# Two transformer layers on eight cores: the projections of half the context and of the memory move from a block ahead of the attention into it

### Which function is being tuned?

```python
def attention_0(x, wq, wk, wv, wo, lq1, lk1, lq2, lk2):       # differential, causal
    lam = exp(sum(lq1 * lk1)) - exp(sum(lq2 * lk2)) + 0.8
    q, k = x @ wq.T, x @ wk.T        # 8 heads x 2 halves x 16, each half RMS-normed
    v = x @ wv.T                     # 8 heads x 32
    y = causal(q1, k1, v) - lam * causal(q2, k2, v)
    return y @ wo.T * 0.2

def retrieval(hidden, memory, ...):  # memory: 256 rows of 128, 8 heads of 128
    Q = layernorm(hidden, g_state, b_state) @ Wq.T
    mn = layernorm(memory, g_mem, b_mem)
    K, V, xi = mn @ Wk.T, mn @ Wv.T, Q
    for _ in range(3):
        xi = entmax15(xi @ K.T * exp(log_beta)) @ V
    return xi @ Wo.T

x = x + attention_0(_layernorm(x), ...)
x = x + silu_ffn(_layernorm(x), w_gate, w_up, w_down)                   # 256 -> 1024 -> 256
x = x + retrieval(_layernorm(x), memory, ...)
x = x + silu_ffn(_layernorm(x), lut[gate_idx], lut[up_idx], lut[down_idx])   # 256 -> 688 -> 256
```

### What does the change do?

`prepare` becomes a class `Context` whose steps are methods. They stand in the engines' lists as stream p, in the order of `CONTEXT_ORDER`; the block of their own, the barrier and the giving back of semaphores are gone. The core's own tokens (group 2) are projected right after the first two pairs; the first scores wait for two pairs of keys and values and for the queries. The other two pairs and the memory stand between attention steps, and the first feed-forward waits for all of them (`await_all`). The roots of the key and query norms are computed on GpSimd by a power of -0.5 (before: square root on ScalarE, reciprocal on VectorE). The tensors of the context no longer share memory with those of the attention. The loads have another order: the core's tokens and the mask earlier, the first feed-forward's weights ahead of the later index tables. Some semaphores of the later stages are merged.

```diff
-            sp.dma_start(mem_x[:, :, :], io["memory"]...)
-            g.lut.load_table(sp, io)
-            g.lut.load_inputs(sp, io, 0)
...
+        pair(0)
+        pair(1)
+        sp.dma_start(g.X[:, :, :], io["x_own"]...).then_inc(self.own_loaded, DMA)
+        pair(2)
+        sp.dma_start(self.mask_f[:, :], io["hidden_keys"]).then_inc(self.mask_loaded, DMA)
+        pair(3)
+        sp.dma_start(self.mem_x[:, :, :], io["memory"]...).then_inc(self.mem_loaded, DMA)
+        g.lut.load_table(sp, io)
+        sp.dma_start(self.m_wk[:, :], io["Wk"]).then_inc(self.w_loaded["m_wk"], DMA)
+        g.lut.load_inputs(sp, io, 0)
+        sp.dma_start(self.m_wv[:, :], io["Wv"]).then_inc(self.w_loaded["m_wv"], DMA)
+        sp.dma_start(g.w_o[:, :, :], io["wo"]...).then_inc(g.wo_loaded, DMA)
+        for n in ("gate", "up", "down"):
+            sp.dma_start(g.w0[n][:, :, :], ...).then_inc(g.w0_loaded, DMA)
+        g.lut.load_inputs(sp, io, 1)
+        g.lut.load_outputs(sp, io, g.filled)
...
-                act.activation(root[:, p, :], sumsq[:, p, :], ACT.Sqrt, bias=rms_eps[:, :], scale=1.0 / HALF)\
-                   .then_inc(root_ready, 1)
...
+    def pool_root(self, pool, i):
+        pool.wait_ge(self.sumsq_ready, i + 1)
+        pool.tensor_scalar(self.mean_sq[:, i, :], self.sumsq[:, i, :], 1.0 / HALF, RMS_EPS, ALU.mult, ALU.add).then_inc(self.mean_sq_ready, 1)
+        pool.wait_ge(self.mean_sq_ready, i + 1)
+        pool.tensor_tensor(self.rroot[:, i, :], self.mean_sq[:, i, :], self.neg_half[:, :], ALU.pow).then_inc(self.rroot_ready, 1)
...
+    def await_ready(self, engine, t):
+        engine.wait_ge(self.kT_taken, self.PAIRS if t else 2)
+        engine.wait_ge(self.v_taken, self.PAIRS if t else 2)
+        if t == 0:
+            engine.wait_ge(self.qT_taken, GROUPS)
+            engine.wait_ge(self.masks_ready, 3)
...
     def pe_scores(self, pe, t, grp, n):
         g, ps = self.g, self.ps
         self.await_slot(pe, ("attn_scores", t, grp, n))
+        if grp == 0 and n == 0:
+            g.context.await_ready(pe, t)
...
 INTERLEAVED = {
     "pe":
-        "a*20 x0 a x0 a x0*4 a*2 x0*2 a x0 a*2 x0 a*2 r0 a r0*2 a r0 a r0*2 x1*10 r1*6 r0*10 r1*10 r0*10 r1*10 r0*6 x0*2 r1*6 "
...
+        "p*12 a p*2 a*2 p*4 a*2 p a p*4 a*4 p*2 a p*2 a*2 p a p a*5 x0 a x0 a x0*2 a x0*2 a x0*2 a*2 x0 a*2 x0 a*2 r0 a r0*2 a "
...
     "act":
-        "a*2 l a*2 l*3 a*3 l*4 a*3 l*2 a l*2 x0 a*2 x0*2 l*4 x0*2 a*2 l*4 a x0 a r0 a l*2 r0*2 l r0 x1 r0*2 l x1*2 r0*4 x1*2 "
...
+        "p*14 a*2 p*5 a*2 p*2 l*4 p a p*2 a*2 l*4 a p*2 a p a p l*3 a l x0 a x0*2 a l x0 l*3 x0 a*2 l*4 a x0 a r0 a l r0*3 l*2 "
...
     "dve":
-        "l*4 a l*4 a l*4 a x0*2 l*3 x0 l x0 a l x0 l x0 l*2 x0*3 l*3 a l r0*2 a x1 r0 x1 r0*7 l x1*2 r0*4 x1 r0 x1 r0 x1*2 r0*2 "
...
+        "p*12 l p*5 l p*5 l p l p l*2 p a l*4 p a p l*4 a x0*2 l*3 x0 l x0 a x0 l*2 x0 l*2 x0*3 l*3 a l r0*2 a x1 r0*2 x1 r0*6 "
...
     "pool":
-        "l*11 x0 l*7 x0 l*5 x1 l r0*4 x1 r0*4 r1*4 l*3 r0*2 r1*2 r0*2 r1*2 l r0*4 r1*8 r0*4 r1*2 r0*2 r1*2 r0*2 r1*4 x0 x1",
+        "p*8 l*6 p l*2 p*2 l*11 x0 l*7 x0 l*6 x1 r0*4 x1 r0*4 r1*4 l*2 r0*2 r1*2 r0*2 r1*2 l*2 r0*4 r1*8 r0*4 r1*2 r0*2 r1*2 "
...
+CONTEXT_ORDER = {
+    "pe":
+        "turn 0, rows 0, turn 1, values 0, rows 1, turn 2, turn_keys 0, rows 2, values 1, turn_keys 1, turn_queries 0, "
+        "turn_queries 1, turn 3, rows 3, values 3, turn 4, turn_keys 3, rows 4, values 4, turn 5, turn_keys 4, memory 0, "
+        "memory 1, memory 2, memory 3, memory 4, memory 5, memory 6, memory 7",
...
-    prepare(nc, io, mem, g, ps)
-    give_back_semaphores(nc, free)
-    main_stages(nc, io, stages, stages, second, g, ps, out)
+    main_stages(nc, io, attention, context, work, second, g, ps, out)
```

More of the change, by code:

```diff
@@ L49 @@
 LUT = 16
+ATTENTION_BYTES = 25 * 1024 + 128
 TILE_BANKS = ((5, 6, 7), (4, 0, 1, 2, 3))
@@ L71, in take @@
         return t
-def give_back_semaphores(nc, free):
-    nc.clear_and_free_semaphores([n for n in sorted(free) if n not in nc.free_semaphores])
-    nc.all_engine_barrier()
 def width(t, kt):
@@ L525, in __init__ @@
         sem = nc.alloc_semaphore
-        self.idx_zeroed, self.table_loaded, self.delta_ready = sem("idx_zeroed"), sem("lut_table_loaded"), sem("lut_delta_ready")
+        self.table_loaded, self.delta_ready = sem("lut_table_loaded"), sem("lut_delta_ready")
         self.gate_loaded, self.up_loaded, self.down_loaded = sem("gate_idx_loaded"), sem("up_idx_loaded"), sem("down_idx_loaded")
@@ L537, in leaf_of, with zero @@
         return self.leaf[k][:, :] if k else self.out[:, n * self.PIECE:(n + 1) * self.PIECE]
-    def zero(self, pool):
-        pool.memset(self.idx[:, self.ALL - C:], 0).then_inc(self.idx_zeroed, 1)
+    def zero(self, pool, filled):
+        pool.memset(self.idx[:, self.ALL - C:], 0).then_inc(filled, 1)
     def load_table(self, sp, io):
@@ L549, in load_inputs, with load_outputs @@
                      io[name].rearrange("(k p) n -> p k n", p=P)).then_inc(loaded, DMA)
-    def load_outputs(self, sp, io):
+    def load_outputs(self, sp, io, filled):
         full = HID1 // P * P
@@ L555, in load_outputs @@
           .then_inc(self.down_loaded, DMA)
-        sp.wait_ge(self.idx_zeroed, 1)
+        sp.wait_ge(filled, 3)
         sp.dma_start(down[0:HID1 - full, F1 - 1, :], io["down_idx"][full:HID1, :]).then_inc(self.down_loaded, DMA)
@@ L593, in act_leaf, with on_pool @@
            .then_inc(self.leaf_by_act, 1)
-    def on_pool(self, n):
-        return self.LEAVES if n < self.EARLY else self.LEAVES // 2
+    @classmethod
+    def on_pool(cls, n):
+        return cls.LEAVES if n < cls.EARLY else cls.LEAVES // 2
     def dve_pick(self, dve, n, k):
@@ L693, in pe_values @@
         if number == 0:
-            pe.wait_ge(g.ones_set, 1)
+            pe.wait_ge(g.filled, 2)
         if n == 0 and (t or grp):
@@ L737, in dve_turn @@
         dve.wait_ge(self.maps_done, n + 1)
+        if n == 0:
+            dve.wait_ge(self.g.context.lambda_step, 5)
         halves = self.y_maps[:, :, :].rearrange("p (b s j) d -> p b s (j d)", s=2, j=self.PAIR)
@@ L790, in __init__ @@
         sem = lambda n: nc.alloc_semaphore(f"{name}_{n}")
-        self.stats_done, self.aggr_done, self.rstd_step, self.normed = sem("stats_done"), sem("aggr_done"), sem("rstd_step"), sem("normed")
+        self.moments_step, self.rstd_step, self.normed = sem("moments_step"), sem("rstd_step"), sem("normed")
         self.turned, self.norm_T_ready, self.full, self.gate_ready = sem("turned"), sem("norm_T_ready"), sem("full"), sem("gate_ready")
@@ L810, in dve_moments @@
         dve.wait_ge(self.before, 1)
-        dve.bn_stats(self.stats[:, :], X).then_inc(self.stats_done, 1)
-        dve.wait_ge(self.stats_done, 1)
-        dve.bn_aggr(self.mean_var[:, :], self.stats[:, :]).then_inc(self.aggr_done, 1)
+        self.g.context.await_all(dve)
+        dve.bn_stats(self.stats[:, :], X).then_inc(self.moments_step, 1)
+        dve.wait_ge(self.moments_step, 1)
+        dve.bn_aggr(self.mean_var[:, :], self.stats[:, :]).then_inc(self.moments_step, 1)
     def pool_rstd(self, pool):
-        pool.wait_ge(self.aggr_done, 1)
+        pool.wait_ge(self.moments_step, 2)
         pool.tensor_tensor(self.rstd[:, 0:1], self.mean_var[:, 1:2], self.g.eps[:, :], ALU.add).then_inc(self.rstd_step, 1)
@@ L895, in __init__ @@
         sem = lambda n: nc.alloc_semaphore(f"{name}_{n}")
-        self.x_stats_done, self.aggr_done, self.rstd_step, self.normed = sem("x_stats_done"), sem("aggr_done"), sem("rstd_step"), sem("normed")
+        self.moments_step, self.rstd_step, self.normed = sem("moments_step"), sem("rstd_step"), sem("normed")
         self.hid_full, self.hid_ready = sem("hid_full"), sem("hid_ready")
@@ L902, in dve_moments @@
         dve.wait_ge(self.before, 1)
-        dve.bn_stats(self.x_stats[:, :], self.g.X[:, self.t, :]).then_inc(self.x_stats_done, 1)
-        dve.wait_ge(self.x_stats_done, 1)
-        dve.bn_aggr(self.mean_var[:, :], self.x_stats[:, :]).then_inc(self.aggr_done, 1)
+        dve.bn_stats(self.x_stats[:, :], self.g.X[:, self.t, :]).then_inc(self.moments_step, 1)
+        dve.wait_ge(self.moments_step, 1)
+        dve.bn_aggr(self.mean_var[:, :], self.x_stats[:, :]).then_inc(self.moments_step, 1)
     def pool_rstd(self, pool):
         var, power, (spread, rstd) = self.mean_var[:, 1:2], self.g.power[:, :], [x[:, :] for x in self.rv]
-        pool.wait_ge(self.aggr_done, 1)
+        pool.wait_ge(self.moments_step, 2)
         pool.tensor_scalar(spread, var, 1.0 + LN_EPS, LN_EPS * LN_EPS, ALU.mult, ALU.add).then_inc(self.rstd_step, 1)
@@ L928, in act_hidden @@
         act.wait_ge(self.hid_full, 1)
-        act.wait_ge(self.g.state_loaded, 2 * DMA)
+        act.wait_ge(self.g.r_loaded, 4 * DMA)
         for kc in range(KC):
@@ L976, in __init__ @@
         self.xi_full, self.xi_ready = sem("xi_full"), sem("xi_ready")
```

(148 more changed lines are left out.)

680 lines of the change are left out of this document (316 added, 364 removed), and 16 rows, old and new, of tables (CONTEXT_ORDER, INTERLEAVED).

### What did one profiled run look like?

How to read it: one execution, slowest core, us unless ns; L and a number is a source line. 1 busy time by engine, 2 the same in 40 slices (tenths; PEclk the granted TensorE clock), 3 DMA queues, 4 the chain that set the end, 5 groups by cost and what they waited for, 6 DMA issues and landing times.

```text
span 278.5 us, 4203 instructions; the slowest of 8 cores (271.1 to 278.5 us)
## 1 busy us (share of the span) xinstructions
PE 204.1 (73%) x1422; PEld 167.9 (60%) x1422; DVE 194.7 (70%) x512; ACT 183.2 (66%) x379; POOL 66.5 (24%) x172
## 2 busy tenths in 40 slices
PE   7699994976999989795899100887617800899996
PEld 7578853644469759594888000866407700899884
DVE  1466686265839779898898999698996999660311
ACT  2145483356377963796579999788888899982110
POOL 5411280404050450522310243412111112120100
PEclk9799996567699999999599755797965965699999
DMA  5659943600000000000000000000000000000000
GB/s 140 175 178 313 315 166 102 204 2 0 0 2 0 2 0 4 0 2 0 1 0 1 0 0 0 2 0 2 2 0 0 0 0 1 2 1 0 2 19 19
DMA packets 9061, 11.57 MB, mean 42 GB/s; under 512 B 1824, under 2 KB 7504, under 8 KB 9040
## 3 DMA queue, kind: packets, MB, share of 16 engines
q1 hardware_dynamic: 7504, 10.45, 11.8%
q10 hardware_dynamic: 1536, 0.86, 1.2%
HBM read 11.04 MB, written 0.26 MB: 41 GB/s over the span
## 4 chain that ended last, share of the span: by engine, by line
PE 33%; DVE 26%; ACT 16%; POOL 6%; issue 3%; DVEq 0%
DVE r_stats L1110 11%; ACT r_over L1091 10%; PE banks L704 5%; PE banks L674 4%; PE banks L848 4%; PE banks L1040 4%; PE banks L1160 3%; PE banks L871 3%; DVE r_top L1065 3%; PE banks L1056 3%; DVE lut_leaf L611 3%; PE banks L941 2%; DVE idx L611 2%; POOL r_nt L1151 2%; ACT probs L687 1%
## 5 line engine op out<-in xcount | busy, mean ns | idle before, releaser
L1091 ACT ACTIVATE r_over<-r_scores,r_nt 128x256 f32<-128x256 f32 x180 | 74.8, 505 | 17.0 <-POOL r_nt L1151 15.0
L1110 DVE BATCH_NORM_STATS2 r_stats<-r_over 128x6 f32<-128x512 f32 x72 | 47.0, 688 | 10.5 <-ACT r_over L1091 9.1
L1160 PE MATMUL banks<-ident,r_over 128*128 128x128 f32 x96 | 17.4, 349 | 43.2 <-ACT r_over L1091 41.3
L1160 PEld LDWEIGHTS banks<-ident,r_over 128*128 128x128 f32 x96 | 14.9, 181 | 45.7 <-issue 42.8
L687 ACT ACTIVATE probs<-banks 128x1792 f32<-128x1792 f32 (+2 forms) x12 | 17.4, 1450 | 18.8 <-PE banks L678 13.7
L1056 PE MATMUL banks<-r_K,r_xi 128*128 128x256 f32 x96 | 23.0, 386 | 6.9 <-ACT r_scores L1081 4.5
L1138 POOL TENSOR_TENSOR r_s_sq<-r_s 128x8 f32<-128x8 f32 x24 | 4.8, 198 | 93.8 <-DVE r_s L1122 93.8
L1040 PE MATMUL banks<-r_scores,r_V 128*128 128x128 f32 x192 | 25.4, 294 | 0.9 <-ACT r_scores L1166 0.9
L1040 PEld LDWEIGHTS banks<-r_scores,r_V 128*128 128x128 f32 x192 | 24.8, 212 | 1.5 <-ACT r_scores L1166 1.2
L1056 PEld LDWEIGHTS banks<-r_K,r_xi 128*128 128x128 f32 x96 | 17.4, 190 | 10.8 <-issue 5.3
L704 PE MATMUL banks<-probs,V 128*64 128x256 f32 (+3 forms) x192 | 22.8, 391 | 0.0
(11 more groups left out here) (140 smaller groups left out, 381.6 us busy)
## 6 DMA issues: line engine op xcount, KB each, us to landing
x_ctx<-in_x_ctx SPq DMA_DIRECT2D x4, 256.0 KB, 7.3
w_gate<-in_w_gate SPq DMA_DIRECT2D x1, 1024.0 KB, 11.6
w_up<-in_w_up SPq DMA_DIRECT2D x1, 1024.0 KB, 13.1
w_down<-in_w_down SPq DMA_DIRECT2D x1, 1024.0 KB, 15.7
r_wq<-in_Wq SPq DMA_DIRECT2D x1, 1024.0 KB, 6.8
r_wo<-in_Wo SPq DMA_DIRECT2D x1, 1024.0 KB, 10.8
idx<-in_gate_idx SPq DMA_DIRECT2D x1, 688.0 KB, 17.1
idx<-in_up_idx SPq DMA_DIRECT2D x1, 688.0 KB, 10.3
```

The lines of the kernel that those rows point to most:

```text
L1091: act.activation(self.over[:, h, :], self.S[:, h, :], ACT.Relu, bias=self.vec["nt"][:, h:h + 1]).then_inc(self.act_relu, 1)
L1110: dve.bn_stats(self.stats[:, h:h + 2, :].rearrange("p a b -> p (a b)"), over[:, h:h + 2, :].rearrange("p a b -> p b a")).then_inc(self.sta ...
L1160: last = pe.transpose(self.ps[:, self.bank(*use), (h % 2 * MC + c) * P:(h % 2 * MC + c + 1) * P], self.over[:, h, c * P:(c + 1) * P], self ...
```

### How fast was the old version?

| what | value |
| --- | --- |
| time, median of 3 runs (lowest to highest) | 279.94 us (279.61 to 280.45) |
| time of the profiled execution | 280.34 us |
| span of its slowest core (all cores) | 278.5 us (271.1 to 278.5) |
| busy: TensorE, VectorE, ScalarE, GpSimd | 204.1, 194.7, 183.2, 66.5 us |
| first instruction of the attention | 44 us |
| first tile's attention added to x | 80 us |
| DMA | 11.57 MB, nearly all in the first 55 us |

### What did the forecast say?

The prediction took TensorE to bound the stretch changed, and VectorE and ScalarE the retrieval from 104 us. Filled idle time (6 us) plus a higher clock (3 us) made about 9 us off: 271 us, range 264 to 277.5.

### What happened to the run time?

Change in run time: +7.4%.

The changed kernel took 300.75 us (299.47 to 302.15, four runs), against 280.19 us for the kernel before in the same comparison: a ratio of 1.0738, 95% interval 1.0682 to 1.0793. It is slower by 7.4%. The profiled execution took 299.47 us, with a span of 297.7 us on its slowest core.

What follows compares the result with a forecast made beforehand.

Steps and rivals of the forecast that it cites:

- The root's move to GpSimd and the load order shift little: In the context's preparation: computing the norms' roots on GpSimd and reordering the loads would change the time little; no size given.
- The first scores at about 26 us: At the start of the first tile's attention: with the queries moved ahead, scores start 18 us earlier than 44.08 us.
- The gain of nine microseconds, six of 10.3 us of TensorE's idle time and three by the clock: From 21 to 80 us: projections fill about 6 us of TensorE's idle time; a higher clock gives 3 us.
- the 0.67: TensorE's granted clock in the 36 us after the barrier, where it was busy 28.48 us; about 19 at full clock.
- the fill: From 21 to 80 us: projections take up six or so of TensorE's 10.3 us of idle time.
- That a shift of the retrieval's start passes to the end: From 104 us: retrieval, bound by VectorE and ScalarE, is unchanged, so a shift of its start reaches the end.
- The strongest way to the other side: First tile's attention: in-order lists hold back exponentials, and late index work delays the second tile; about 284 us, slower 0.08.

### Why was the prediction wrong?

**The main cause.** The changed kernel took 300.75 us instead of 280.19 because the roots of the key and query norms went to GpSimd, where one power of 128x32 takes 5.4 us. Before, a square root on ScalarE (0.32 us) and a reciprocal on VectorE (0.35 us) did it. With the roots put back and all else as changed the kernel took 276.89 us, 0.980 of the kernel before; with nothing but the roots moved in the kernel before it took 300.65 us, 1.067. Both sides of the cause are shown.

**"The root's move to GpSimd and the load order shift little": this step failed.** It had no term in the sum. The trace of the kernel before had rows of the same operation, GpSimd's power of the token norms, over two columns and over one:

```profile
28.38 0.69 POOL L210 TENSOR_TENSOR p_rstd<-p_rstd,p_power 128x2 f32<-128x2 f32 x1
...
81.12 0.55 POOL L819 TENSOR_TENSOR ffn_rstd<-ffn_rstd,power 128x1 f32<-128x1 f32 x1
```

They differ by 0.14 us for one column. For the 32 columns of the new power that makes an estimate of about 5 us, and 5.43 us was measured. Each root stands between the sums of squares of one group of tokens (a pair of 128-row tiles) and the division by its norms. That stretch went from 0.94 to 5.96 us, 5.0 us longer, and TensorE's transposes of the divided keys and queries stood still behind it. These waits make 20.5 of the 31.0 us that TensorE was idle up to the end of the first tile's attention; before, it was idle 14.9 us there in all. Three of the five roots lie ahead of the first scores and two inside the first tile's attention.

The Trainium skill, in "GPSIMD Engine Reference", opening section, calls GpSimd the wrong choice for ordinary elementwise arithmetic, with VectorE roughly twice as fast. The direction agrees, but here the power took 5.43 us against 0.35 us for VectorE's reciprocal of the same shape, far more than twice.

The loads, the other half of that sentence, were off too. The changed kernel lets ScalarE issue ten loads before its first work, which began at 14.19 us on the slowest core, though the transposes that it reads had ended at 8.54. Moving the seven small ones to SyncE, with the roots left on GpSimd, brought 6.0 us (294.73 us).

**The first scores at about 26 us: missed through the same step.** They came at 45.4 us. With the roots put back they came at 30.9, and with the seven small loads taken off ScalarE as well at 27.4. So the order of the new lists allows about what was forecast; the price of one operation took it away.

**The gain of nine microseconds, six of 10.3 us of TensorE's idle time and three by the clock: never reached, and divided otherwise.** With the roots put back, the first tile's attention ended 7.1 us earlier than in the kernel before (72.9 against 80 us), on the slowest core of each run. TensorE was idle 15.0 us up to there, as before (14.9): the projections filled gaps behind the first scores (4.9 us idle instead of 7.5), and new gaps came ahead of them (10.2 us instead of 7.4). All of the 7.1 us is busy time: the same 436 matmuls took 57.87 us instead of 65.10, at a granted clock of 0.95 instead of 0.83. The clock has two levels, 1.2 and 2.4 GHz, and these are means between them. Before, TensorE fell to 0.50 behind the pause at the barrier and stood at 0.67 over the next 36 us; with projections between the scores the comparable stretch had 0.96.

The forecast took the 0.67 for the kernel's, but it was that of four cores. On the other four cores of the same run the same 262 matmuls behind the same barrier stood at 0.83 to 0.89 and took 31 us instead of 36. By the medians of all eight cores the idle time fell from 15.4 to 12.6 us and the busy time from 61.6 to 58.0. So the clock gave between 4 and 7 us where 3 were counted, and the fill between none and 3 where 6 were. No run removed the pause alone, so that the clock stayed up for want of it is likely but not shown. In time the kernel with the roots back gained 2.0% (1.2% to 2.8%), about 5.5 us, less than the 9 forecast.

**That a shift of the retrieval's start passes to the end: held.** From the end of the first tile's attention to the end of the span it was 198 us in the kernel before, 198.5 in the changed kernel, and 197.7 to 199.1 us in the four other kernels.

**The strongest way to the other side** was named as lists taken in order, where a key or memory step that waits for its load or bank holds back the exponentials, with 284 us. The lists can pass a delay on, but they did not make it: the interleaved lists without the power are faster than the kernel before (276.89 us), and the power without interleaved lists is as slow as the whole change (300.65 us).

### What carries over to other kernels?

Price every operation that a change moves to another engine at its new shape, also where the change's main point is elsewhere; one row at 2 columns says nothing safe about 32, but rows at two widths give the price of a column. An operation of a few microseconds between two steps of a chain that is walked five times costs most of its length each time, however idle its engine is: here five times 5.0 us more cost about 20 us in the kernel before, where nothing else was changed. Read the clock of a stretch on all cores before a sum rests on it. Where a rework bundles several moves, undo also the one that looked cheapest: here that turned 7.4% slower into 2.0% faster.

### What did the runs show of the hardware that was not expected?

- GpSimd's power grows with the columns: 0.55 us for 128x1, 0.70 us for 128x2, 5.43 us for 128x32, about 0.16 us a column, while its multiply and add over the same 128x32 took 0.22 to 0.31 us. "GPSIMD Engine Reference" of the Trainium skill, section 3.1 (elementwise, side-by-side cycle accounting), gives about 2.6 cycles an element for an operation on two tensors, with an addition as its example. At the 1.2 GHz of its section 1 that is an estimate of 0.07 us for 32 columns; for the power the trace does not agree.
- Small loads issued by a compute engine hold up its work: the seven on ScalarE's queue were issued from 2.28 to 12.86 us in the changed kernel, single ones up to 3.27 us, and ScalarE's first work came behind them at 14.19 us. With these loads issued by SyncE it came at 8.88 us.
- With the roots put back, square roots stand between the exponentials, and ScalarE loaded tables three times between 30 and 48 us, 1.28 us each. From the end of one activation to the start of the next, with a load between them, it took 1.31 us. "ScalarE: Activation LUTs" of the Trainium skill, section on table sets, says that exp and sqrt lie in different sets, about 5.3 us for the two loads. The trace agrees on the loads, but two of them took 2.6 us here, half of that.
